# Masks of preceding tiles summed by VectorE, and two more groups of a norm placed inside the expert combination

### What does this kernel compute?

```python
h = _layernorm(x) * (1 + cb) + sb
logits = h @ gate_w.T                        # 2048 tokens, 64 experts
topv, topi = jax.lax.top_k(logits, 8)        # 8 experts a token
rw = softmax(topv)
...
out = out + sh_g * sh_out                    # experts of each token, and a shared expert
x = x + gb * out
# second layer
h = _layernorm(x) * (1 + ca) + sa
q, k, v = h @ W_query, h @ W_key, h @ W_value
```

### Which lines change?

In routing, VectorE adds the masks of the preceding tiles, one tile after another, into `earlier16` (after choose(1), choose(2) and choose(3)). TensorE then forms each half of the ranks with three matmuls, after the tile counts are known, and the counts with one matmul instead of 16. The load of the last piece of `big`, in which `earlier16` lies, also waits for the ranks. In the combination, statistics and rows of group 2 are made after tiles 11 and 13, with GpSimd's power behind the gathers of tile 13; transposes and modulation of groups 1 and 2 are done in the same block as those of group 0. The next block transposes and modulates group 3 alone.

```diff
@@ -599,13 +599,15 @@
 
         def first_transposes(pe):
 
-            pe.wait_ge(s_early, 1)
-            ln_transposes(0, 0).then_inc(s_first, 1)
+            for g in range(NG - 1):
+                pe.wait_ge(s_early, g + 1)
+                ln_transposes(g, 2 * g).then_inc(s_first, 1)
 
         def first_modulate(act):
 
-            act.wait_ge(s_first, 1)
-            ln_modulate(1, SHIFT_A, SCALE_A, 0, 0)
+            for g in range(NG - 1):
+                act.wait_ge(s_first, g + 1)
+                ln_modulate(1, SHIFT_A, SCALE_A, g, 2 * g)
 
         kept = len(held)
 
@@ -840,6 +842,9 @@
             key = lg[:, :, :].rearrange("p t e -> p (t e)")[:, 0:NT * E0].rearrange("p (t e) -> p t e", t=NT)
 
             m16 = sb(st, "chosen_mask", [P, NT, E0], F16)
+            sums_at = sh_at + KC * P
+            earlier16 = big[:, sums_at:sums_at + (NT + 1) * E0 // 2].bitcast(F16).rearrange("p (t e) -> p t e", e=E0)
+            s_cum = sem("c_chosen_before")
             top = sb(st, "top", [P, NT, TOPK])
             pos = sb(st, "slot_plus_one", [P, NT, TOPK])
             slots = sb(st, "slot", [P, NT * TOPK], I32)
@@ -937,6 +942,7 @@
                         sp.dma_start(room[0:H, cols], a["down0"][:, cols]).then_inc(s_wdn, 16)
                     sp.wait_ge(s_m, NG)
                     sp.wait_ge(s_shgu, NG)
+                    sp.wait_ge(s_rank, BATCH)
                     sp.dma_start(big[:, TAIL:], a["gu0"][:, TAIL:]).then_inc(s_tail, 16)
                     sp.wait_ge(s_l, NT)
                     sp.dma_start(room[0:H, RING:], a["down0"][:, RING:]).then_inc(s_wdn, 16)
@@ -1037,24 +1043,14 @@
                         nc.tensor.matmul(ps[:, S_BANK0[t % 4], 0:D], sh_in[:, t * P:(t + 1) * P], shdown,
                                          start=True, stop=True).then_inc(s_shd_p, 1)
 
-                    def tiles_of(t, n):
-
-                        return bc(m16[:, t, :], 1, n)
-
-                    def bank(n):
-
-                        return ps[:, n, :].rearrange("p (t e) -> p t e", t=TB)
-
-                    def within(n, first):
-
-                        return nc.tensor.matmul(bank(n), tri16[:, :], m16[:, n * TB:(n + 1) * TB, :],
-                                                start=first, stop=False)
-
-                    def before(n):
-
-                        for t in range(TB - 1):
-                            nc.tensor.matmul(bank(n)[:, t + 1:, :], ones16[:, :], tiles_of(n * TB + t, TB - 1 - t),
-                                             start=False, stop=False)
+                    def ranks(n):
+
+                        out = ps[:, n, :].rearrange("p (t e) -> p t e", t=TB)
+                        ts = slice(n * TB, (n + 1) * TB)
+                        nc.tensor.matmul(out, tri16[:, :], m16[:, ts, :], start=True, stop=False)
+                        nc.tensor.matmul(out, ones16[:, :], earlier16[:, ts, :], start=False, stop=False)
+                        nc.tensor.matmul(out, q16[:, :], bc(later16[:, :], 1, TB), start=False,
+                                         stop=True).then_inc(s_rank, 1)
 
                     scores(0)
                     for t in range(NT):
@@ -1075,22 +1071,12 @@
                     shared(0)
                     logits(3)
                     pe.wait_ge(s_cst, 2)
-                    pe.wait_ge(s_m, 2)
-                    within(0, True)
-                    before(0)
-                    for t in range(TB):
-                        nc.tensor.matmul(bank(1), ones16[:, :], tiles_of(t, TB), start=t == 0, stop=False)
-                    pe.wait_ge(s_m, NG)
-                    for t in range(NT):
-                        last = nc.tensor.matmul(ps[0:E0, 5, 0:1], m16[:, t, :], ones16[:, 0:1], start=t == 0,
-                                                stop=t == NT - 1)
-                    last.then_inc(s_cnt, 1)
-                    within(1, False)
-                    before(1)
+                    pe.wait_ge(s_cum, NG)
+                    nc.tensor.matmul(ps[0:E0, 5, 0:1], earlier16[:, NT, :], ones16[:, 0:1], start=True,
+                                     stop=True).then_inc(s_cnt, 1)
                     pe.wait_ge(s_q, 1)
                     for n in range(BATCH):
-                        nc.tensor.matmul(bank(n), q16[:, :], bc(later16[:, :], 1, TB), start=False,
-                                         stop=True).then_inc(s_rank, 1)
+                        ranks(n)
                     nc.tensor.matmul(ps[0:E0, 5, 1:2], tri16[0:E0, 0:E0], q16[:, 0:1], start=True,
                                      stop=True).then_inc(s_end, 1)
                     shared(1)
@@ -1158,6 +1144,7 @@
                     pe.wait_ge(s_ye, UNITS0)
                     for t in range(NT):
                         shared_down(t)
+                    pe.wait_ge(s_she, NT)
                     first_transposes(pe)
 
                 @block.scalar
@@ -1345,13 +1332,31 @@
                             statistics((6, 12, 14).index(t))
                         if t in (7, 13, 15):
                             rows((7, 13, 15).index(t))
+                    def summed(g):
+
+                        step = b_link(dve)
+                        if g == 0:
+                            step(nc.vector.memset(earlier16[:, 0, :], 0.0))
+                        dve.wait_ge(s_m, g + 1)
+                        for t in range(4 * g, 4 * g + 4):
+                            last = nc.vector.tensor_tensor(earlier16[:, t + 1, :], earlier16[:, t, :], m16[:, t, :],
+                                                           ALU.add)
+                            if t < 4 * g + 3:
+                                step(last)
+                        last.then_inc(s_cum, 1)
+                        dve.wait_ge(s_cum, g + 1)
+
                     output(NT - 1)
                     statistics(3)
                     choose(0)
                     rows(3)
                     choose(1)
+                    summed(0)
+                    summed(1)
                     choose(2)
+                    summed(2)
                     choose(3)
+                    summed(3)
 
                     dve.wait_ge(s_exd, NG)
                     link(nc.vector.tensor_scalar(esg[:, :], esg[:, :], 1.0, None, ALU.add))
@@ -1488,10 +1493,10 @@
                             conditioned(t - 1)
                         if t in (7, 8):
                             guarded(t - 7)
-                        if t in (3, 7):
+                        if t in (3, 7, 11):
                             dve.wait_ge(s_ac, t + 1)
                             ln_stats(t // 4, link)
-                        if t in (5, 9):
+                        if t in (5, 9, 13):
                             ln_rows(dve, (t - 5) // 4, s_early, 2)
                     dve.wait_ge(s_ac, NT)
 
@@ -1769,7 +1774,7 @@
 
                     @block.gpsimd
                     def _(pool):
-                        ln_pool(pool, 2, range(GB, NG))
+                        ln_pool(pool, 2, range(NG - 1, NG))
                         for j in range(NJ):
                             pool.wait_ge(s_p2, j + 1)
                             if j >= 4:
@@ -1806,7 +1811,7 @@
                             at = place[v, n]
                             bank = row_bank(at)
                             if at == 0:
-                                pe.wait_ge(s_h, NG - 1)
+                                pe.wait_ge(s_h, 1)
                                 pe.wait_ge(s_v, NT // BATCH // 2)
                             if s_free[at] is not None:
                                 pe.wait_ge(s_mx, s_free[at] + 1)
@@ -1869,17 +1874,14 @@
 
                         def transposed(g):
 
-                            if g >= GB:
-                                pe.wait_ge(s_ln, g - GB + 1)
-                            if g >= 2:
-                                pe.wait_ge(s_h, g - 1)
+                            pe.wait_ge(s_ln, 1)
                             ln_transposes(g, 0).then_inc(s_lnt, 1)
 
                         def product(j, k):
 
                             g, w, m = projected(j)
-                            if k == 0 and g and j % 2 == 0:
-                                pe.wait_ge(s_h, g)
+                            if k == 0 and g == NG - 1 and j % 2 == 0:
+                                pe.wait_ge(s_h, 1)
                             if k == 0 and 8 <= j < 10:
                                 pe.wait_ge(s_v, 2 * (j - 8) + 6)
                             elif k == 0 and j >= 4:
@@ -1915,7 +1917,6 @@
                                 valued(TB + u - 16, 0 if u % 2 else u // 2 + 5)
 
                         for g in range(GB):
-                            transposed(g + 1)
                             for j in range(4 * g, 4 * g + 4):
                                 for k in range(KC):
                                     product(j, k)
@@ -1952,7 +1953,7 @@
```

(10 more changed lines are left out.)

### Where does the old version spend its time?

One profiled execution on the slowest core, in us unless ns is written; L12 is line 12 of the kernel. 1 busy time (PEld: TensorE's weight loads), 2 busy tenths in 40 slices (PEclk: granted clock), 3 DMA queues, 4 the chain that ended last, 5 costly groups with the idle time before them and its releaser, 6 DMA issues. The chain is left out here.

```text
span 1198.2 us, 16894 instructions
## 1 busy us (share of the span) xinstructions
PE 907.4 (76%) x5172; PEld 581.5 (49%) x5172; DVE 867.4 (72%) x2535; ACT 567.9 (47%) x1243; POOL 520.0 (43%) x532
## 2 busy tenths in 40 slices
PE   6899976888888885000007989999988899999887
PEld 5766744666666664000004433333322467688565
DVE  6467887599999773666445888788887569777465
ACT  3322267566666663000004457777767543434553
POOL 3100048777777775777764431111112144453000
PEclk9989985899999996555558999999999999999899
DMA  5070161676766765333332622222211300110001
GB/s 161 1 279 19 38 159 27 184 211 208 212 213 210 218 210 186 103 98 98 103 94 94 214 76 73 72 73 72 73 19 28 117 27 28 53 53 1 1 27 45
DMA packets 74522, 124.97 MB, mean 104 GB/s; under 512 B 12282, under 2 KB 52288, under 8 KB 73024
## 3 DMA queue, kind: packets, MB, share of 16 engines
q1 hardware_dynamic: 58944, 81.80, 22.3%
q0 software_dynamic: 15360, 41.96, 12.3%
q10 hardware_dynamic: 128, 0.13, 0.1%
HBM read 83.80 MB, written 35.66 MB: 100 GB/s over the span
## 5 line engine op out<-in xcount | busy, mean ns | idle before, releaser
L2026 DVE CUSTOM_DVE_ANT_0 masked<-ps,causal 128x128 f32<-128x128 f32 (+7 forms) x256 | 181.1, 754 | 40.8 <-PE ps L1825 39.8
L1539 POOL DMA_INDIRECT h_t<-modulated_rows,ga_rows x192 | 182.6, 951 | 60.8 <-issue 55.5
L145 PE MATMUL ps<-consts,xn 128*128 128x128 f32 x128 | 20.1, 309 | 171.7 <-PEq L78 104.1
L1551 POOL DMA_INDIRECT big<-expert_rows,slot x128 | 125.9, 984 | 53.0 <-issue 40.5
L2006 ACT ACTIVATE xn<-ps 128x512 f32<-128x512 f32 (+3 forms) x256 | 111.7, 511 | 44.1 <-PE ps L1847 43.2
L1458 DVE SCALAR_TENSOR_TENSOR xn<-big,weights,xn 128x256 f32<-128x256 f32 x128 | 62.5, 488 | 84.1 <-DMA big<-expert_rows,slot 80.1
L151 ACT ACTIVATE h_t<-ps,modc 128x512 f32<-128x512 f32 x24 | 17.4, 777 | 189.0 <-PE ps L145 97.7
L1130 PE MATMUL ps<-h_t,xn 128*128 128x128 f32 x768 | 103.1, 278 | 0.0
L145 PEld LDWEIGHTS ps<-consts,xn 128*128 128x128 f32 x128 | 16.8, 160 | 177.0 <-issue 109.8
L1130 PEld LDWEIGHTS ps<-h_t,xn 128*128 128x128 f32 x768 | 94.8, 194 | 0.6 <-issue 0.6
L1118 PE MATMUL ps<-consts,h_t 128*128 128x128 f32 x384 | 64.1, 291 | 40.3 <-DMA h_t<-modulated_rows,ga_rows 39.8
(11 more groups left out here) (321 smaller groups left out, 2190.3 us busy)
## 6 DMA issues: line engine op xcount, KB each, us to landing
expert_rows<-h_t SPq DMA_DIRECT2D x96, 256.0 KB
qk<-qk_parts SPq DMA_DIRECT2D x72, 128.0 KB, 2.7
big<-in_gu SPq DMA_DIRECT2D x8, 1024.0 KB, 11.6
qk_parts<-parts SPq DMA_DIRECT2D x16, 384.0 KB, 2.6
raw<-in_mlp SPq DMA_DIRECT2D x16, 384.0 KB, 3.0
room<-in_down SPq DMA_DIRECT2D x4, 1024.0 KB, 10.7
h_t<-modulated_rows,ga_rows POOLq DMA_INDIRECT x192
h_t<-qk_parts SPq DMA_DIRECT2D x24, 128.0 KB, 2.6
```

The source lines that it names most:

```text
L1539: nc.gpsimd.indirect_dma_start(xg[:, u % 4, i, :], None, row_dram, bass.IndirectOffsetOnAxis(ap=idxg[:, 2 * u + i:2 * u + i + 1].bitcast(U ...
L1551: nc.gpsimd.indirect_dma_start(yg[:, t % 2, k, :], None, y_dram, bass.IndirectOffsetOnAxis(ap=slots[:, n:n + 1].bitcast(U32), axis=0))\
L2026: nc.vector.tensor_tensor_reduce(masked[:, at % 2, 0:k], ps[:, bank:bank + (k + GW - 1) // GW, :] .rearrange("p a n -> p (a n)")[:, 0:k], ...
```

### What were the times without the change?

| | |
|---|---|
| median of 3 runs | 1200.5 us (1199.18 to 1200.57) |
| profiled execution, its own time | 1200.01 us |
| its span in the trace | 1198.2 us |
| TensorE busy | 907.4 us (76%) |
| VectorE busy | 867.4 us (72%) |
| ScalarE busy | 567.9 us (47%) |
| GpSimd busy | 520.0 us (43%) |
| granted TensorE clock, mean of the span | 0.895 |

### What was predicted before the run?

The change was taken to lengthen pace-setting work in two of three stretches, routing and combination: +3.0 + 1.2 - 1.0 (projection) = +3.2 us, taken a little lower for unseen slack: 1203.3 us, range 1200.6 to 1206.0.

### Did it help?

New time over old: 1.0054, so slower.

The kernel with the change took 1206.29 us (median of 9 runs, 1204.26 to 1209.84), the kernel before 1200.21 us (10 runs): a ratio of 1.0054, 95% interval 1.0043 to 1.0064. It is 6.1 us slower.

A forecast was written before the change was run, and what follows sets the result against it.

The forecast's parts named there:

- Routing, forecast +3 us: Routing: additions on VectorE and rank matmuls behind the tile counts delay the one-hot work through to the end, about +3 us.
- The choice of the last group's experts (choose(3)): Routing: eight additions before choose(2) hold back ScalarE's copy of the last logits, so choose(3) slips by about 1 us.
- From the last mask's start to the counts: Routing: the last four additions stand between last mask and counts, about 0.7 us net of the dropped count matmuls.
- From that cast to the first shared product: Routing: six rank matmuls instead of two wait for the tile counts, at 0.3 us each, 1.2 us more.
- The shared products: Routing: at TensorE's lower clock, where four took 3.14 us against 5.42 for twelve, another 1 us could be added.
- The clock behind the idle time: Routing: TensorE idles some 5 us before the rank matmuls, so its clock can then be at the lower level.
- Combination, forecast +1.2 us: Combination: GpSimd issues gathers without a pause, so the extra pow costs its 1.05 us and a gap, +1.2 us.
- Projection, forecast -1 us: Second layer's projection: two groups of transposes go, but a load wait and slow clock leave -1 us, not -2.5 us.
- The way to the other side: Whole kernel: additions hide, clock stays up, projection regains 2.5 us, routing loses 0.5 us: 1199.7 us; faster by over 0.2%: 0.09.

The follow-up runs named there:

- The norm part alone: Only statistics, power, rows, transposes and modulation of groups 1 and 2 moved into the combination, routing as in the kernel before: 1199.05 us, ratio 0.9987.

### Why was the prediction wrong?

The prediction was 1203.3 us with a range up to 1206.0; 1206.29 us was measured. The direction was right, the size was not. Main cause: the routing part of the change (the additions on VectorE, and six rank matmuls instead of two behind the tile counts). Made alone, and with TensorE's program lengthened by 35 idle-time matmuls so that no instruction packet fell into the stores of the projection, it was 4.9 us slower than the kernel before (1204.74 against 1199.83). The norm part alone was 1.3 us faster. The rest is a side effect that the prediction did not have: the change moved an instruction packet (some 16 KB of TensorE's program, which is loaded while the kernel runs) into a store of the projection.

- **Routing, forecast +3 us: right in mechanism, too small.** The step was that additions on VectorE and six rank matmuls behind the tile counts delay the one-hot work. In the trace the first row gather came 5.55 us later (211.93 against 206.38), 0.88 of which was there before routing: +4.7 us. Two other traces with the old routing were 1.4 us quicker in this stretch than the one compared with, so this is a lower figure. Step by step to the end of the shared products, less that 0.88:
  - The choice of the last group's experts (choose(3)) slipped by 0.54 us (159.09 against 157.67) behind the additions; forecast 1.
  - From the last mask's start to the counts 1.69 us instead of 0.58, and from the counts to the cast of the tile counts 0.59 instead of 1.46: +0.24 together; forecast 0.7.
  - From that cast to the first shared product 3.42 us instead of 0.92: +2.5; forecast 1.2. The six rank matmuls took about 0.50 us each at the lower clock. This is the term that was mis-sized: it was priced at the 0.3 us of the two of before, which ran at the upper clock.
  - The shared products 7.23 us instead of 5.42: +1.8; the prediction named the lower clock, priced it at 1 us and left it out of its +3. The granted clock was 0.50 for the first 3.7 us of them, and 1.00 throughout in the kernel before. 0.54 + 0.24 + 2.5 + 1.8 = 5.1 us; 0.4 us of it came back in the one-hot work.
- **The clock behind the idle time.** It fell as feared. In the routing part alone with 22 matmuls put into the idle time it fell too, only later, in the one execution that was traced: shared products 7.69 us. What brings it down here stays open.
- **Combination, forecast +1.2 us: wrong.** The step was that GpSimd issues its gathers without a pause, so that the norm's extra power costs its full length. The power does take its 1.04 us and a gap on GpSimd, but there was a pause: a gap of 2.34 us after the next gather, which shrank to 1.3 us. From the first gather back to the last tile the norm part alone took 170.41 us, the kernel before 170.34 and the kernel after 170.18.
- **Projection, forecast -1 us: the step that failed outright.** The first score matmul was to come about 1 us sooner, as two groups of transposes are gone from the block. That the removed transposes are worth little is right, but they are worth still less than forecast: with the norm part alone the first score came 25.25 us into the block instead of 25.46, because the load of the stored parts gates it and the slow clock now falls on the products. But in the kernel after it came at 26.61 us. An instruction packet of TensorE lay in the last store of parts (pieces of queries and keys that go to DRAM and are loaded back for the scores), whose landing let the loads start 4.06 us instead of 2.31 us after the issue. TensorE then idled 3.30 us, its granted clock over the first scores was 0.66 instead of 1.00, and the rest of the kernel took 537.3 us instead of 536.0. Against the norm part alone that is 1.4 us to the first score and 1.4 us behind it: 2.8 us. The kernel after was not run with the packet moved away, so these 2.8 us are an estimate from two traces.
- **That it is the packet.** The routing part alone was 1209.72 us; 35 matmuls more, in idle time, moved the packet away and gave 1204.74 us. The kernel before, with 96 more matmuls in idle time and nothing of the change, got the packet into the store and went from 1199.83 to 1204.15 us. In the traces the landing and what follows the first score make 3.6 us of each of these two differences (1.9 to 2.0 us and 1.6 us). The rest lies ahead of that; in the second pair the clock rose about 2.8 us later at the block's start and the stores were issued 1.4 us later, which no run ties to the packet.
- **The parts are not independent.** The norm part was worth 1.3 us by itself, but 3.4 us beside the new routing (1209.72 against 1206.29 us). With the packet in the store in both, the block without its first transposes had its stores issued 1.4 us sooner (12.54 against 13.94 us).
- **The sum again.** +4.9 (routing without the packet) - 1.3 (norm) + 2.8 (packet) = +6.4 us, by medians and one trace, against +6.1 us measured.
- **The range.** Its upper end had no room for the routing terms at their slow-clock prices together with a loss in the projection. The way to the other side, with 2.5 us back from the projection, did not come about: with the norm part alone TensorE waited 1.50 us for a load ahead of the first score, so what it saved before that brought 0.2 us.

### What carries over to other kernels?

Price matmuls that follow an idle stretch at the lower clock, both the moved ones and those behind them: here 0.50 us instead of 0.3 us each, and 7.23 us instead of 5.42 us. Work taken off a slack engine and put in front of a gate on another was a loss here, though its instructions were fewer (35 matmuls fewer on TensorE, and 4.9 us more even with the packet out of the store). A change to the length of TensorE's program moved one of its instruction packets into a store that the next step waited for; before a difference of a few us is put down to the edit, look in the DMA view for an instruction packet in the stretch, and time the kernel with some idle-time instructions more.

### What did the runs show of the hardware?

- Instruction packets (q8, about 16 KB) come with TensorE's program: 42 of them for 5172 matmuls in the kernel before, 43 with 96 matmuls more. In the kernel before most steps are 105 to 149 matmuls, some 72 to 96. The one of interest came after 2457 matmuls in the kernel before and 2451 in the one after, though the block it fell into had begun after 2444 and 2425. 22 matmuls added 480 us ahead of the block left it about as deep in the block as it was (15.1 instead of 14.6 us); 35 or 96 added in the combination moved it (14.6 to 5 us, 4.3 to 15 us). How its place is chosen is open.
- One such packet made a store land 1.8 to 2.1 us later (4.06 to 4.37 us from issue to the load instead of 2.27 to 2.31), and this, with the idle time and the lower clock that follow, made 2.8 us in the kernel after by its trace and 3.6 us in two pairs that differ in it, whose medians differ by 4.3 and 5.0 us.
- A busy stretch does not secure the clock: after 4.91 us of back-to-back matmuls and two waits of 1.15 and 0.77 us the granted clock was still 0.93 from 162 to 164 us, and then 0.50 from 164 to 170 us, while TensorE was busy throughout those 6 us.
- Short waits of TensorE ahead of the first scores did not all have the same outcome: after 0.64 and 1.50 us the granted clock stayed at 1.00, after 2.58 to 3.30 us it fell to 0.50 within 1 us of the first score.
